# Reordering the first three tiles of a fused audio tower on all engines, with an unchanged set of operations but two fewer dummy matmuls

### What does this kernel compute?

```python
h = max_pool(x, window 2, stride 1)            # tokens: pool, blur, pool
h = depthwise_conv(h, [2, 4, 2] / 8)
h = max_pool(h, window 2, stride 2)            # 128 frames are left
n = layernorm(h)                               # attention
Q, K, V = n @ Wq + bq, n @ Wk + bk, n @ Wv + bv
h = h + softmax(causal(Q @ K.T / sqrt(64))) @ V
xn = layernorm(layernorm(h)) * gamma + beta    # mixture of 8 experts, 2 chosen for each token
w  = softmax over the top 2 of (xn @ Wr + br), 0 for the others
h  = h + sum over e of w[e] * (gelu(xn @ W1[e] + b1[e]) @ W2[e] + b2[e])
```

### Which lines change?

No product, copy or reduction of the computation is added or taken away; orders are rewritten. On TensorE the four products that fold `w1_sb` go behind the projection of tile 0 (the second `keep_warm(2)`, two dummy products, goes), `turn_probs(1)` goes behind the first two `up` of tile 0, `turn_x1(2)` and `project(2)` go ahead of other work, and in step 3 alone `down(0, 0)` and `down(0, 1)` go behind `attend` and `down(0, 2)` goes next to `down(0, 3)`. On VectorE `take_v(0)` goes ahead of `pool_pairs(2)`, `take_w1_rest(0)`, `take_w1_rest(1)` and `pool_pairs(4)` go later, `smallest(1)` goes ahead of `scale_2(0)`; in step 3 `combine(0, 0)` goes behind `moments_2`, and in every step `combine(d, 1)` goes ahead of `take_w(r)`. On ScalarE `take_x1(2)` goes ahead of `gelu(0, 2)`.

```diff
--- before.py
+++ after.py
@@ -518,8 +518,8 @@
             gelu(0, 0)
             gelu(0, 1)
             share_gap(0)
+            take_x1(2)
             gelu(0, 2)
-            take_x1(2)
             gelu(0, 3)
             take_u(2)
             gelu(0, 4)
@@ -732,15 +732,18 @@
                 rank(r)
                 variance_1(p + 1)
                 choose(r)
-                combine(d, 0)
+                if d > 0:
+                    combine(d, 0)
                 take_v(p)
                 if live(o):
                     finish(o)
                 residual(t)
                 weigh(r)
                 moments_2(t)
+                if d == 0:
+                    combine(d, 0)
+                combine(d, 1)
                 take_w(r)
-                combine(d, 1)
                 scale_2(t)
                 combine(d, 2)
                 combine(d, 3)
@@ -792,19 +795,19 @@
                                 w1_hi[:, 4 * half:4 * half + 4].rearrange("p e h -> p (e h)").bitcast(F32),
                                 ALU.subtract).then_inc(ffn_w_ready, 1)
 
+            take_v(0)
             pool_pairs(2)
-            take_v(0)
             smallest(0)
-            take_w1_rest(0)
-            take_w1_rest(1)
             take_even(2)
             pool_pairs(3)
-            pool_pairs(4)
+            take_w1_rest(0)
             residual(0)
             moments_2(0)
             pool_z(2)
+            smallest(1)
             scale_2(0)
-            smallest(1)
+            take_w1_rest(1)
+            pool_pairs(4)
             moments_1(2)
             variance_1(2)
             take_even(3)
@@ -1060,21 +1063,24 @@
                 up(r, 0)
                 turn_x1(p)
                 up(r, 1)
-                if d == 0:
-                    down(d, 0)
-                    down(d, 1)
                 turn_probs(t)
                 project(p)
                 if live(o):
                     close(o)
                 attend(t)
-                down(d, 2)
+                if d == 0:
+                    down(d, 0)
+                    down(d, 1)
+                else:
+                    down(d, 2)
                 up(r, 2)
                 up(r, 3)
                 score(p)
                 turn_w(r)
                 up(r, 4)
                 up(r, 5)
+                if d == 0:
+                    down(d, 2)
                 down(d, 3)
                 up(r, 6)
                 up(r, 7)
@@ -1100,15 +1106,14 @@
             MM(mixed[:, 5 * C:5 * C + E], beta_row[:], wr_sb, start=True, stop=True)
             pe.wait_ge(centre_ready, 2)
             MM(mixed[:, 5 * C + E:5 * C + 2 * E], centre_g[0:C], wr_sb, start=True, stop=True).then_inc(folds_done, 1)
+            turn_x1(0)
+            keep_warm(2)
+            project(0)
             pe.wait_ge(w1_in, 16)
             pe.wait_ge(h_ready, 1)
             for half in range(2):
                 rows_of = slice(half * C, (half + 1) * C)
                 MM(hidden[half][:], centre_g[rows_of], w1_sb[rows_of], start=True, stop=True).then_inc(w1_centred, 1)
-            turn_x1(0)
-            keep_warm(2)
-            project(0)
-            keep_warm(2)
             score(0)
             blur_even(2)
             turn_x1(1)
@@ -1122,16 +1127,16 @@
             blur_odd_first(3)
             turn_x2(0)
             blur_odd_rest(3)
-            turn_probs(1)
             logits(0)
             up(0, 0)
             up(0, 1)
+            turn_probs(1)
             attend(1)
+            turn_x1(2)
             up(0, 2)
             up(0, 3)
+            project(2)
             blur_even(4)
-            turn_x1(2)
-            project(2)
             turn_w(0)
             up(0, 4)
             up(0, 5)
```

### What did one profiled run look like?

One profiled execution on the slowest core, in us unless ns is written; L12 is line 12 of the kernel. 1 busy time (PEld: TensorE's weight loads), 2 busy tenths in 40 slices (PEclk: granted clock), 3 DMA queues, 4 the chain that ended last, 5 costly groups with the idle time before them and its releaser, 6 DMA issues.

```text
span 140.0 us, 2552 instructions
## 1 busy us (share of the span) xinstructions
PE 128.2 (92%) x665; PEld 75.2 (54%) x666; DVE 107.1 (77%) x534; ACT 86.5 (62%) x157; POOL 57.3 (41%) x64
## 2 busy tenths in 40 slices
PE   6899799768899999999999999999898999997993
PEld 2384446255664644865585558545654545552452
DVE  3288799889859589798798969894688778578271
ACT  4021362176785886985998599769964887572400
POOL 3011930261164127814960584264015912705570
PEclk9999999999999999999999999999999999999999
DMA  3989600000058004810841191138049000472902
GB/s 76 319 207 408 224 0 0 0 5 0 5 128 174 2 9 122 177 37 5 194 115 37 16 249 39 40 91 216 6 134 205 0 5 7 132 205 81 243 23 75
DMA packets 9166, 14.05 MB, mean 100 GB/s; under 512 B 960, under 2 KB 3520, under 8 KB 9152
## 3 DMA queue, kind: packets, MB, share of 16 engines
q1 hardware_dynamic: 8432, 13.12, 35.4%
q10 hardware_dynamic: 720, 0.77, 2.5%
HBM read 12.70 MB, written 1.18 MB: 99 GB/s over the span
## 4 chain that ended last, share of the span: by engine, by line
PE 64%; issue 9%; DMA 9%; DVE 7%; ACT 5%; POOL 4%; ACTq 0%; POOLq 0%; DVEq 0%
PE expert L934 18%; PE hidden L920 11%; PE hidden L921 8%; DMA w_bc<-w_dram 4%; DMA x_sb<-in_x 3%; PE mixed L993 3%; PE scores L973 3%; DVE yw L713 3%; PE mixed L1005 3%; PE turned L981 2%; ACT g_sb L481 2%; PE scores L961 2%; PE turned L946 2%; PE scores L963 2%; POOL rstd L337 1%
## 5 line engine op out<-in xcount | busy, mean ns | idle before, releaser
L481 ACT ACTIVATE g_sb<-hidden,b_f 128x512 f32<-128x512 f32 x64 | 40.8, 683 | 18.2 <-PE hidden L921 15.4
L934 PE MATMUL expert<-g_sb,w_b 128*64 128x512 f32 x120 | 30.6, 609 | 1.4 <-DVE yw L713 0.7
L920 PE MATMUL hidden<-x2t,w_hi 128*128 128x512 f32 x64 | 29.0, 453 | 2.2 <-ACT g_sb L481 2.2
L921 PE MATMUL hidden<-x2t,w_lo 128*128 128x512 f32 x64 | 25.2, 394 | 0.0
L713 DVE SCALAR_TENSOR_TENSOR yw<-expert,w_b,w_bc 128x512 f32<-128x512 f32 x30 | 21.7, 742 | 3.7 <-DMA w_bc<-w_dram 2.5
L357 POOL TENSOR_TENSOR rstd<-ve,minus_half 128x4 f32<-128x4 f32 x8 | 8.1, 1010 | 37.6 <-DVE ve L652 37.6
L920 PEld LDWEIGHTS hidden<-x2t,w_hi 128*128 128x128 f32 x64 | 12.1, 189 | 16.3 <-issue 15.0
L375 POOL TENSOR_TENSOR y<-yw 128x512 f32<-128x512 f32 x8 | 10.3, 1287 | 14.2 <-DVE yw L713 7.3
L441 ACT ACTIVATE probs<-masked,least 128x128 f32<-128x128 f32 x32 | 10.2, 391 | 6.1 <-DVE least L627 6.0
L934 PEld LDWEIGHTS expert<-g_sb,w_b 128*64 128x64 f32 x120 | 6.9, 135 | 11.8 <-issue 7.5
L337 POOL TENSOR_TENSOR rstd<-ve,minus_half 128x4 f32<-128x4 f32 x8 | 9.1, 1136 | 10.0 <-DVE ve L611 10.0
(11 more groups left out here) (143 smaller groups left out, 220.8 us busy)
## 6 DMA issues: line engine op xcount, KB each, us to landing
w_bc<-w_dram SPq DMA_DIRECT2D x30, 256.0 KB, 4.5
x_sb<-in_x SPq DMA_DIRECT2D x3, 768.0 KB, 7.8
out<-h_all SPq DMA_DIRECT2D x7, 128.0 KB, 1.9
x_sb<-in_x SPq DMA_DIRECT2D x2, 384.0 KB, 5.0
w_bc<-w_dram ACTq DMA_DIRECT2D x2, 256.0 KB, 5.6
w_cols_sb<-in_w_cols SPq DMA_DIRECT2D x1, 260.0 KB, 9.1
w_b<-in_w SPq DMA_DIRECT2D x1, 258.0 KB, 8.5
w_sb<-in_w SPq DMA_DIRECT2D x1, 256.0 KB, 6.3
```

The costliest lines, as they stand in the source:

```text
L481: nc.scalar.activation(g_sb[r % 2][e][:], hidden[e % 2][:], ACT.Gelu, bias=b1_f[:, e:e + 1]).then_inc(g_ready, 1)
L920: MM(hidden[e % 2][:], w1_hi[:, e], x2t[r % 2][:], start=True, stop=False)
L921: MM(hidden[e % 2][:], w1_lo[:, e], x2t[r % 2][:], start=False, stop=True).then_inc(hidden_done, 1)
L934: last = MM(pair_bank(d, q)[half * C:(half + 1) * C], w2_sb[:, 2 * q + half], g_sb[d % 2][2 * q + half][:], start=True, stop=True)
```

### How long did it take before?

| | before |
|---|---|
| median of 3 runs | 142.15 us (141.72 to 142.31) |
| profiled execution, its own time | 141.81 us |
| span of the profiled execution | 140.0 us |
| TensorE (matmul) busy | 128.2 us, 92% |
| VectorE busy | 107.1 us, 77% |
| ScalarE busy | 86.5 us, 62% |
| GpSimd busy | 57.3 us, 41% |
| chain that ended last | TensorE 64%, issue 9%, DMA 9%, VectorE 7%, ScalarE 5%, GpSimd 4% |

### What did the forecast say?

The prediction took VectorE to bound the prologue and TensorE to be packed from about 32 us on. Its terms, +0.1 - 0.19 + 0.1, summed to nearly zero; it forecast 141.9 us, range 141.0 to 142.8.

### Faster or slower?

The edit saved 1.0% of the run time.

| | before | after |
|---|---|---|
| device time, median | 142.0 us (141.72 to 142.31, 4 runs) | 140.5 us (140.15 to 141.08, 4 runs) |
| profiled execution, its own time | 141.81 us | 140.8 us |
| span of the profiled execution | 140.0 us | 139.0 us |
| TensorE busy | 128.2 us | 127.0 us |

The ratio of the times is 0.9898, with a 95% interval of 0.9852 to 0.9943: about 1.45 us faster by the ratio, 1.5 us by the medians. The predicted 141.9 us, "no change", was wrong.

The account below looks back on a forecast made before the run.

Parts of the forecast that it names:

- From step 4 on TensorE is as full as before: Steps 4 onward: TensorE stays as packed as before, so nothing is won there and the end merely shifts with it.
- In step 3 the wait of 0.19 us goes, and 0.1 us comes in ahead of turn_probs(2): Step 3, TensorE: the 0.19 us wait ahead of down(0, 3) goes; about 0.1 us comes, meeting tile 2's exponentials.
- The prologue gives back what attention won: Prologue: expert products start up to 2 us earlier but wait at score(2), which starts near 37.9 us, 0.1 us later.
- the unbroken stretch: Prologue, VectorE without waits from score(1)'s end near 24.2 us through take_v(2): 11.85 + 0.6 + 1.2 = 13.65 us.
- The two moved pieces: Prologue, VectorE: halves of take_w1_rest(1) and pool_pairs(4) enter the stretch before take_v(2), adding 0.6 and 1.2 us.
- The forecast's loss from the two pieces moved into the full stretch: Strongest slower case, prologue: take_w1_rest(1) and pool_pairs(4) delay take_v(2) and score(2) by 0.9 us; 143.0 us, chance slower 0.15.
- The forecast of the faster side: Prologue: VectorE's chain is shorter than summed and score(2) starts 1 us earlier, giving 141.1 us; chance faster 0.30.

### Why was the prediction wrong?

The time was 140.5 us against 142.0 us before, a ratio of 0.9898 (0.9852 to 0.9943), where 141.9 us, no change, was forecast. **The main cause is the exchange of `combine(d, 1)` and `take_w(r)` in VectorE's step.** Made alone in the kernel before, it took the time to 141.22 us against 142.09 us measured beside it, a ratio of 0.9926 (0.9901 to 0.9951). Undone alone in the changed kernel, it left 141.56 us, and steps 4 to 6 took 39.30 us again instead of 38.52. The prologue brings another 0.55 us and the order of step 3 another 0.1 us by the trace.

**"From step 4 on TensorE is as full as before": wrong, and this is the step that failed.** The forecast priced only step 3 and took the later steps as untouched, though the diff changes VectorE's order in every step. In each of steps 3 to 6 of the kernel before, TensorE waited for a free bank ahead of `down(d, 3)`. In steps 4 to 6 VectorE had been free earlier, but stood at `take_w`, waiting for a transpose of TensorE, with a combine behind it whose input was ready. In step 4 the wait for the transpose was 0.35 us on VectorE and 0.26 us came through to TensorE (2.05 us from `score` to `down(1, 3)` before, 1.79 us after). The period of a step fell from 13.10 to 12.84 us in three steps, 0.78 us in all. The step repeats, so its small wait had to be multiplied.

**"In step 3 the wait of 0.19 us goes, and 0.1 us comes in ahead of turn_probs(2)": right in kind, too small in size.** Step 3 fell from 15.09 to 14.74 us, 0.35 us against a forecast of 0.09. The wait was read off the row as 0.19 us, but cost 0.24 us: with the exchange alone the step took 14.85 us. With the step's new order alone it took 14.74 us, so the order gave 0.11 us more, where a loss of 0.1 us was expected. The loss came, and was larger: from `turn_probs(2)` to `attend(2)`, start to start, TensorE took 1.72 us instead of 1.38, 0.22 us of it a wait for ScalarE's `take_x1(3)`, which stands behind the exponentials of tile 2. The forecast had no term for what gave back more than that, such as `down(0, 2)` and `down(0, 3)`, which take 1.87 us side by side and took 2.07 us apart.

**"The prologue gives back what attention won": wrong by 0.65 us, for `score(2)` started at 37.25 us and not near 37.9.** The forecast took `score(2)` to wait for `take_v(2)` already before the change. It did not: TensorE reached it there without a wait, and its last idle time ahead of it was 0.56 us at `project(2)`, for ScalarE. After the change VectorE does set the time of `score(2)`, as the forecast had it: TensorE waits 0.69 us for `take_v(2)`. But VectorE was earlier than the sum: the unbroken stretch began at 23.81 us, 0.4 us before the forecast 24.2, and lasted 13.29 us instead of 13.65, so `take_v(2)` ended at 37.10 us instead of 37.85.

The early start comes from a mis-sized term, `pool_pairs(2)`: it was carried over at the 1.6 us that it took before, but that time held a wait. Before, VectorE's maximum of two SBUF inputs and GpSimd's centring started within 0.03 us of each other, and both engines paid: 1.66 us for the maximum and 2.00 us for GpSimd's power behind the centring. With GpSimd held back until the maximum was over, and no other change, they took 1.22 and 1.01 us and `score(2)` came 0.46 us earlier. After the change, `take_v(0)` stands in front, the maximum starts 0.8 us later, behind the centring, and takes 1.22 us. The Trainium skill, SBUF — State Buffer, section "Who interferes with whom", has a VectorE instruction with two SBUF inputs contend with a GpSimd instruction that reads SBUF. The traces agree: 1.66 us beside the centring, 1.22 us without it.

The short stretch comes mostly from the waits that the old one held. The forecast took 0.3 us of wait out of it; from start to start, against the changed kernel, it had held 0.39 us ahead of the copy of tile 0's logits and 0.16 us ahead of `take_w(0)`. The two moved pieces cost 1.74 us, against 1.8 forecast.

The forecast's loss from the two pieces moved into the full stretch was real: `take_w1_rest(1)` and `pool_pairs(4)` do lengthen VectorE's way to `take_v(2)`. With `take_v(0)` moved forward alone, `logits(1)` came 29.59 us behind a fixed product of the start-up; with all the prologue's moves 29.82 us; before 30.37 us. So one move wins 0.78 us, and the others together take 0.23 us of it back (one trace each). Which of them takes how much was not separated.

**The forecast of the faster side** named the right direction of error for the prologue (a shorter chain of VectorE), yet not the steady state, where the larger part lay.

**The sum.** The terms of the forecast add up to +0.01 us, which is 142.16 us; the rest of the way to 141.9 had no term. The traces give -0.55 us for the prologue, -0.35 for step 3 and -0.78 for steps 4 to 6, and -1.62 us up to the last `logits`, with small differences beside them. The profiled execution gives 0.61 us back at its end, by a longer wait for the last routing weights to return through DMA (3.09 us, 2.46 us in the profile before). VectorE waited 2.3 to 2.6 us there in the six other variants, and two executions of the changed kernel had spans of 138.3 and 138.4 us, 1.6 to 1.7 us under the 140.0 us of before. Why the transfer was late that once stays open.

### What carries over to other kernels?

Multiply a wait inside a repeated step by the number of steps, and check for every edit in a repeated function whether it stands in front of or behind that wait; an in-order engine that waits for another engine holds up the ready work behind it too, and whoever waits for that work. Read the length of a wait on TensorE from start to start of the instructions around it rather than from the idle figure, and don't take a producer that ends just ahead of its consumer for what the consumer waits for: look for the idle time. Don't carry over a duration that was longer than the same operation's elsewhere in the trace: `pool_pairs(3)` and `pool_pairs(4)` took 2.35 us together, 1.18 each, in the trace of before, which already hinted that 1.66 us held a wait. When a bundle of moves gains, try its parts: here one line of the prologue alone gave 0.78 us by the trace and the bundle 0.55 us.

### What did the runs show of the hardware?

An elementwise maximum on VectorE (128x1024, both inputs in SBUF) took 1.66 us when GpSimd's subtraction (128x256) started 0.03 us ahead of it, and 1.22 us otherwise. GpSimd's tiny power (128x4), queued behind, took 2.00 us while the maximum ran, 1.01 us otherwise; spans on GpSimd are rough, but from its start to the next start it was 2.15 us against 1.16 and 1.17 us.

When the power stood first, nothing was lost: it had started 0.24 us (changed kernel) or 0.49 us (`take_v(0)` moved alone) ahead of the maximum, and both took their short times, 1.22 and 1.0 us, though they overlapped. The Trainium skill, SBUF — State Buffer, section "Summary: rules for kernel authors", has whichever issues second block until the first finishes, when VectorE has two SBUF inputs and the GpSimd instruction reads SBUF. By that rule the maximum would have waited for the power; here it didn't, so the measurement decides. So the cost depended on which instruction stood at the moment the other began, not on overlap alone; whether the power was harmless for its few elements or for its kind was not tested. GpSimd's scaling behind it began while the maximum still ran and took 0.76 us in the changed kernel and 1.00 us with `take_v(0)` moved alone; before, it began after the maximum's end and took 0.61 us.
